# Keys, values and an energy gate of two attention layers made in earlier stages, and one reordering of the dense experts

**Trace summary.** One profiled execution on the slowest core, in us unless ns is written; L12 is line 12 of the kernel. 1 busy time (PEld: TensorE's weight loads), 2 busy tenths in 40 slices (PEclk: granted clock), 3 DMA queues, 4 the chain that ended last, 5 costly groups with the idle time before them and its releaser, 6 DMA issues. The chain is left out here.

```text
span 1320.2 us, 22141 instructions
## 1 busy us (share of the span) xinstructions
PE 1160.1 (88%) x7702; PEld 830.3 (63%) x7702; DVE 893.1 (68%) x1720; ACT 705.2 (53%) x1295; POOL 424.8 (32%) x458
## 2 busy tenths in 40 slices
PE   4999999879999928999699799975999999899977
PEld 3878787657777714554565455654677677546655
DVE  3687778578888883332578844655888888845646
ACT  3766666357877733232366434543555555345545
POOL 3423233223343350000245515641222232235521
PEclk8999999879999967999699979995999999999969
DMA  5000000011010000000000000001000000000001
GB/s 171 2 1 1 1 1 2 0 35 33 16 32 0 1 10 1 1 0 1 18 13 18 10 11 1 2 6 47 17 18 17 17 17 0 13 1 2 2 17 32
DMA packets 16600, 19.59 MB, mean 15 GB/s; under 512 B 6784, under 2 KB 12800, under 8 KB 16512
## 3 DMA queue, kind: packets, MB, share of 16 engines
q1 hardware_dynamic: 15792, 16.25, 4.3%
q10 hardware_dynamic: 720, 2.16, 0.5%
HBM read 17.36 MB, written 1.05 MB: 14 GB/s over the span
## 5 line engine op out<-in xcount | busy, mean ns | idle before, releaser
L1043 DVE TENSOR_TENSOR f_h_lo<-f_h,f_h_hi 128x512 fp32r<-128x512 f32 x128 | 124.6, 973 | 21.5 <-ACT f_h_hi L976 18.4
L674 DVE TENSOR_TENSOR f_h_lo<-f_h,f_h_hi 128x512 fp32r<-128x512 f32 x144 | 118.3, 862 | 25.5 <-ACT f_h_hi L653 25.1
L1893 DVE TENSOR_REDUCE a_top<-psum 128x8 f32<-128x1024 f32 x64 | 78.4, 1225 | 79.2 <-PE psum L1647 79.2
L968 ACT ACTIVATE f_silu<-psum 128x512 f32<-128x512 f32 x128 | 75.9, 593 | 85.1 <-PE psum L69 85.0
L644 ACT ACTIVATE f_h<-psum,f_bias 128x512 f32<-128x512 f32 x144 | 97.6, 687 | 38.2 <-PE psum L69 37.8
L67 PE MATMUL psum<-f_h_hi,f_w_hi 128*128 128x512 f32 (+1 forms) x272 | 109.7, 403 | 5.2 <-DVE f_h_lo L1043 4.5
L1786 ACT ACTIVATE a_probs_t<-psum 128x1024 f32<-128x1024 f32 x64 | 65.5, 1024 | 79.1 <-PE psum L1663 79.1
L2061 POOL TENSOR_TENSOR a_probs<-a_probs,a_rden 128x1024 f32<-128x1024 f32 x32 | 60.8, 1901 | 145.4 <-DVE a_rden L2374 145.4
L68 PE MATMUL psum<-f_h_lo,f_w_hi 128*128 128x512 f32 (+1 forms) x272 | 107.0, 394 | 0.0
L69 PE MATMUL psum<-f_h_hi,f_w_lo 128*128 128x512 f32 (+1 forms) x272 | 106.2, 391 | 0.0
L1036 DVE TENSOR_TENSOR f_h<-f_silu,psum 128x512 f32<-128x512 f32 x128 | 87.3, 683 | 25.5 <-ACT f_silu L968 24.0
(11 more groups left out here) (316 smaller groups left out, 3074.9 us busy)
## 6 DMA issues: line engine op xcount, KB each, us to landing
f_raw<-in_f_w SPq DMA_DIRECT2D x9, 514.5 KB, 3.6
f_raw<-in_f_w SPq DMA_DIRECT2D x8, 544.0 KB, 3.5
a_qk<-in_a_w ACTq DMA_DIRECT2D x4, 512.0 KB, 7.2
f_raw<-in_f_w SPq DMA_DIRECT2D x8, 192.0 KB, 2.3
x_rows<-in_x SPq DMA_DIRECT2D x4, 256.0 KB, 9.4
ctxt<-in_ctx_t SPq DMA_DIRECT2D x4, 256.0 KB, 9.1
out_x<-x_rows SPq DMA_DIRECT2D x1, 1024.0 KB, 5.1
a_probs_t<-in_pick_expert SPq DMA_DIRECT2D x1, 512.0 KB, 3.6
```

What stands on the lines that cost most here:

```text
L674: dve.tensor_tensor(m.h_lo[q][:, h], m.h[q][:, h], m.h_hi[q][:, h].bitcast(F32), ALU.subtract).then_inc(s[f"h_lo{q}"], 1)
L968: act.activation(m.silu[k % 2][0:size, :], bank(g, 2 * (k % 2))[0:size, :], ACT.Silu).then_inc(s["silu"], 1)
L1043: dve.tensor_tensor(m.h_lo[q][0:size, h], m.h[q][0:size, h], m.h_hi[q][0:size, h].bitcast(F32), ALU.subtract).then_inc(s[f"h_lo{q}"], 1)
L1893: dve.tensor_reduce(top[b % 2][:, h * 2 * HG:(h + 1) * 2 * HG], bank(g, S_BANK, 2).rearrange("p (h t) -> p h t", t=S), AX.X, ALU.max, nega ...
```

**Starting point.**

| what | value |
|---|---|
| median of 3 runs | 1323.54 us |
| the profiled execution | 1322.1 us, span 1320.2 us |
| PE, DVE, ACT, POOL busy | 88%, 68%, 53%, 32% |
| mean granted PE clock | 0.93 |
| stage a1, its 128 steps | about 505 to 625 us of the span |
| stage a2 | about 756 to 888 us |
| stage f2 | about 888 to 1147 us |
| stage a3 | about 1147 to 1267 us |
| stage f3 | about 1267 to 1315 us |

**Computes.**

```python
x = x + L0_xattn(_layernorm(x), ctx_1024, ctx_1024, mask, ...)   # stage a0
x = x + L0_ffn(_layernorm(x), ...)                               # f0: 8 dense experts, ReLU, gated by a router
x = x + L1_xattn(_layernorm(x), ctx_1024, ctx_1024, ...)         # a1: recurrence over 128 steps
x = x + L1_ffn(_layernorm(x), ...)                               # f1
x = x + L2_xattn(_layernorm(x), ctx_1024, ctx_1024, ctxb, ...)   # a2: attention with an energy gate
x = x + L2_ffn(_layernorm(x), ...)                               # f2: 8 gated experts
x = x + L3_xattn(_layernorm(x), ctx_1024, ctx_1024, ...)         # a3: attention
x = x + L3_ffn(_layernorm(x), ...)                               # f3: 1 dense expert

# L1, one step of the recurrence
state = tanh((gate * state + (1.0 - gate) * inp) @ A.T + inp @ Bm.T)

# L2 attention (L3 is the same without energy and gate)
Q, K, V = q_x @ Wq + bq, k_x @ Wk + bk, v_x @ Wv + bv            # per head of 8 numbers
energy = abs(energy_coeffs).mean(-1)
energy = energy / (energy.max(-1, keepdims=True) + 1e-08)
gate = (energy > 0.1) * 0.9 + 0.1                                # one number per key
out = softmax((Q @ K.T / sqrt(8)) * gate[:, None, None, :]) @ V
```

**Modification.** The weights, biases and results of a2's and a3's keys and values move to memory that outlives a stage (`g.a2_w`, `g.a2_bias`, `g.rows`, `g.r`). In the recurrence, eight steps each make the values of two sequences, a few make the energy gate, eight spread the gate over the partitions and eight make the keys; those steps run this work in place of the three filler matmuls (the eight that spread keep one). In the opening of f2's experts PE makes a3's keys ahead of the turning of the gates and a3's values around the first two widenings; ACT and DVE take them out of PSUM. Stages a2 and a3 then open with the normalization alone. In f0 and f3, PE makes the first product of the second chunk ahead of the turning of the gates, and DVE splits the first hidden chunk ahead of copying the turned gates.

```diff
@@ dense experts (f0, f3): PE
+    def opening(ep, last):
+        body(ep, last, raised=1)
     up(0, 0, 0)
+    up(0, 0, 1)
     turn_gates_tensor(pe, g, r)
-    over_experts_loop(pe, n_experts, body)
+    over_experts_loop(pe, n_experts, body, opening)
@@ dense experts: DVE
     router_vector(dve, g, r, kind, where)
+    split_lo(0, 0, 0)
     turn_gates_vector(dve, g, r)
-    split_lo(0, 0, 0)
@@ gated experts, f2 alone: PE
+    def next_keys(c):
+        if c == 0:
+            pe.wait_ge(aside["w"], 16)
+            pe.wait_ge(n.sem["lo_ready"], NCH)
+        pe.matmul(bank(g, c), g.a2_w[:, WK:WK + D], g.ctxt[:, c * CH:(c + 1) * CH], start=True, stop=True).then_inc(aside["k_mm"], 1)
+    def next_values(c):
+        if c >= 2:
+            pe.wait_ge(aside["k_out"], c + 1)
+        for b in range(c * TPC, (c + 1) * TPC):
+            last = pe.matmul(next_values_bank(g, c)[:, (b - c * TPC) * S:(b - c * TPC + 1) * S], g.ctxt[:, b * S:(b + 1) * S],
+                             g.a2_w[:, WV:WV + D], start=True, stop=True)
+        last.then_inc(aside["v_mm"], 1)
     if m.gate_input:
+        for c in range(NCH):
+            next_keys(c)
         turn_gates_tensor(pe, g, r)
+        next_values(0)
+        next_values(1)
         widen(0, 0, 0)
         widen(0, 0, 1)
+        next_values(2)
+        next_values(3)
+        pe.wait_ge(aside["k_out"], NCH)
+        pe.wait_ge(aside["v_out"], NCH)
         up(0, 0, 0)
@@ gated experts, f2 alone: ACT
         router_scalar(act, r, kind)
+        act.wait_ge(aside["bias"], 16)
+        for c in range(NCH):
+            act.wait_ge(aside["k_mm"], c + 1)
+            act.activation(g.rows[:, c * CH:(c + 1) * CH], bank(g, c), ACT.Identity, bias=g.a2_bias[:, 1:2]).then_inc(aside["k_out"], 1)
         input_hi(0, 0, 0)
@@ gated experts, f2 alone: DVE
         gate_input(0, 0, 0)
+        dve.wait_ge(aside["bv"], 16)
+        for c in range(NCH):
+            dve.wait_ge(aside["v_mm"], c + 1)
...
+            dve.tensor_tensor(out, next_values_bank(g, c).rearrange("p (t h c) -> p t h c", h=HEADS, c=DH),
+                              g.a3_bv[:, :].rearrange("p (h c) -> p h c", c=DH).unsqueeze(1).to_broadcast([128, TPC, HEADS, DH]),
+                              ALU.add).then_inc(aside["v_out"], 1)
@@ the recurrence
+        VALUES_AT, ENERGY_AT, TURN_ENERGY_AT = (18, 20, 24, 28, 30, 50, 52, 56), (54, 61, 62, 63, 66, 68, 70), 60
+        SPREAD_AT, KEYS_AT = (82, 84, 88, 92, 94, 97, 99, 101), (103, 105, 107, 109, 111, 113, 115, 117)
+        def aside(j):
+            return bank(g, IN_BANK if j % 2 else GATE_BANK)[:, 0:2 * S]
@@ the recurrence: DVE
+            def values_out(j):
+                dve.wait_ge(e.sem["v_mm"], j + 1)
...
+            def keys_out(j):
+                dve.wait_ge(e.sem["k_mm"], j + 1)
+                dve.wait_ge(e.sem["wide"], j + 1)
+                dve.scalar_tensor_tensor(out=pair_of_tiles(e.keys, j), in0=aside(j), scalar=g.a2_bias[:, 1:2],
+                                         in1=pair_of_tiles(e.wide, j), op0=ALU.add, op1=ALU.mult).then_inc(e.sem["k_out"], 1)
...
+                if piece(t - 1, VALUES_AT) is not None:
+                    values_out(piece(t - 1, VALUES_AT))
+                if piece(t, ENERGY_AT) is not None:
+                    energy(piece(t, ENERGY_AT))
+                if piece(t - 1, KEYS_AT) is not None:
+                    keys_out(piece(t - 1, KEYS_AT))
@@ the recurrence: ACT
+            def wide(j):
+                act.wait_ge(e.sem["spread"], j + 1)
+                act.activation(pair_of_tiles(e.wide, j), aside(j), ACT.Copy).then_inc(e.sem["wide"], 1)
...
+                if piece(t - 1, SPREAD_AT) is not None:
+                    wide(piece(t - 1, SPREAD_AT))
@@ the recurrence: PE
+            def values(j):
+                if j >= 2:
+                    pe.wait_ge(e.sem["v_out"], j - 1)
+                for i in range(2):
+                    b = 2 * j + i
+                    last = pe.matmul(aside(j)[:, i * S:(i + 1) * S], g.ctxt[:, b * S:(b + 1) * S],
+                                     g.a2_w[:, WV:WV + D], start=True, stop=True)
+                last.then_inc(e.sem["v_mm"], 1)
...
+            def keys(j):
...
+                pe.matmul(aside(j), g.a2_w[:, WK:WK + D], pair_of_tiles(g.ctxt, j), start=True, stop=True).then_inc(e.sem["k_mm"], 1)
...
+                elif piece(t, VALUES_AT) is not None:
+                    inputs_drained(t)
+                    values(piece(t, VALUES_AT))
+                elif t == TURN_ENERGY_AT:
+                    turn_energy()
+                elif piece(t, SPREAD_AT) is not None:
+                    inputs_drained(t)
+                    spread(piece(t, SPREAD_AT))
+                    keep_up(1)
+                elif piece(t, KEYS_AT) is not None:
+                    keys(piece(t, KEYS_AT))
                 else:
                     keep_up(3)
@@ stages a2 and a3: PE
-            pe.wait_ge(s["raw"], 16)
             for c in range(NCH):
-                pe.matmul(bank(g, 4 + c), wt[:, WK:WK + D], chunk(g.ctxt, c), start=True, stop=True).then_inc(s["k_mm"], 1)
-            if gated:
...
-            for c in range(NCH):
-                if gated:
-                    pe.wait_ge(e.sem["wide"], c + 1)
-                for j in range(TPC):
-                    last = pe.matmul(seq(bank(g, c), j), seq(g.ctxt, c * TPC + j), wt[:, WV:WV + D], start=True, stop=True)
-                last.then_inc(s["v_mm"], 1)
-            for c in range(NCH):
-                pe.wait_ge(s["v_out"], c + 1)
                 pe.wait_ge(n.sem["rows_act"], (c + 1) * TPC // 2)
                 pe.wait_ge(n.sem["rows_dve"], (c + 1) * TPC // 2)
@@ stages a2 and a3: DVE
-            for c in range(NCH):
-                values_out(c)
-            if gated:
-                for c in range(NCH):
-                    keys_out(c)
```

More of the change, by code:

```diff
@@ L304, in router_alloc @@
     m.gate3 = sb(nc, ctx, p + "gate3", B * NB3 * E, BF16)
-    m.wide = [sb(nc, ctx, f"{p}gate_wide{i}", CH) for i in range(2)]
+    m.wide = [sb(nc, ctx, f"{p}gate_wide{i}", CH) for i in range(2)] if wide else None
     m.sem = sems(nc, p + "rt_", "loaded w_hi w_lo logits step diff expd gate3 turned copied wide wide_used copied0 copied1")
@@ L518, in turn, with over_experts_loop @@
     return ep * NCH + (i * (NCH // 2) + c // 2)
-def over_experts_loop(eng, n_experts, body):
+def over_experts_loop(eng, n_experts, body, opening=None):
     if n_experts > 2:
-        with eng.Fori(0, n_experts // 2 - 1) as ep:
+        if opening:
+            opening(0, False)
+        with eng.Fori(1 if opening else 0, n_experts // 2 - 1) as ep:
             body(ep, False)
@@ L527, in over_experts_loop @@
     else:
-        body(0, True)
+        (opening or body)(0, True)
 def load_expert_weights(sp, s, raw, dram, n_experts, first_is_loaded=False):
@@ L617, in down, with body @@
         last.then_inc(s[f"down{q}"], 1)
-    def body(ep, last):
+    def body(ep, last, raised=0):
         steps = steps_of(ep, n_experts)
         for step in steps:
-            if not (last and step == steps[-1]):
+            if not (last and step == steps[-1]) and not (raised and step == steps[0]):
                 up(*next_step(*step))
@@ L753, in stage_l0_ffn @@
         n, z, r, a = Bag(), Bag(), g.f0_router, add_alloc(nc, ctx, p)
+        r.wide = [sb(nc, ctx, f"{p}gate_wide{i}", CH) for i in range(2)]
         n.hi, n.lo, n.rows, n.sem = g.x_hi, g.x_lo, g.rows, None
@@ L896, in gated_alloc, with next_values_bank, gated_tensor @@
     return m
-def gated_tensor(pe, g, n, r, m):
+def next_values_bank(g, c):
+    return bank(g, OUT0 + c if c < 2 else c)
+def gated_tensor(pe, g, n, r, m, aside):
     s, nb = m.sem, m.nb
@@ L1215, in stage_l1_recurrence @@
         gs = [sb(nc, ctx, f"{p}gs{i}", B) for i in range(2)]
+        e = Bag()
+        e.raw, e.bv = sb(nc, ctx, p + "e_raw", B * 32), sb(nc, ctx, p + "e_bv", D)
+        e.rows = sb(nc, ctx, p + "e_rows", B)
+        e.cols, e.gate = sb(nc, ctx, p + "e_cols", S, rows=B), sb(nc, ctx, p + "e_gate", S, rows=B)
+        e.top, e.rtop = sb(nc, ctx, p + "e_top", 1, rows=B), sb(nc, ctx, p + "e_rtop", 1, rows=B)
+        e.wide, e.keys, e.values = ret, g.rows, g.r
+        e.sem = sems(nc, p + "e_", "w bias bv raw ones rows turned step gate spread wide k_mm k_out v_mm v_out")
         part_hi, part_lo = n.hi, n.lo
@@ L1226, in stage_l1_recurrence, with pair_of_tiles, piece @@
         ST_HI, ST_LO, OUT_MM, OUT = 22, 23, 25, 27
+        VALUES_AT, ENERGY_AT, TURN_ENERGY_AT = (18, 20, 24, 28, 30, 50, 52, 56), (54, 61, 62, 63, 66, 68, 70), 60
+        SPREAD_AT, KEYS_AT = (82, 84, 88, 92, 94, 97, 99, 101), (103, 105, 107, 109, 111, 113, 115, 117)
+        def pair_of_tiles(a, j):
+            return a[:, j * 2 * S:(j + 1) * 2 * S]
+        def aside(j):
+            return bank(g, IN_BANK if j % 2 else GATE_BANK)[:, 0:2 * S]
+        def piece(t, at):
+            return at.index(t) if t in at else None
```

(110 more changed lines are left out.)

50 lines of the change are left out of this document (25 added, 25 removed).

**After the run.** Run time went down by 0.78%.

The changed kernel takes 1312.74 us (median of 4 runs, 1312.01 to 1313.80) beside 1321.95 us for the kernel before (4 runs): a ratio of 0.9922, with a 95% interval of 0.9902 to 0.9943. The forecast was 1304.5 us, 1299 to 1311.

| stage | before, us | after, us | difference | forecast |
|---|---|---|---|---|
| a0 | 271.1 | 272.6 | +1.5 | 0 |
| f0 | 211.1 | 209.7 | -1.4 | -1.0 |
| a1, the recurrence | 151.0 | 155.9 | +4.9 | +1.0 |
| f1 | 122.7 | 122.7 | 0.0 | 0 |
| a2 | 131.9 | 119.8 | -12.1 | -15.5 |

The account below looks back on a forecast made before the run. The openings of a2 (30.5 us) and a3 (19.0 us), where nothing of the sequence loop can start, were taken as the cost to cut; -15.5 - 4.0 + 1.5 + 1.0 - 2.0 = -19.0 us gave 1304.5 us, range 1299 to 1311.

Parts of the forecast that it names:

- a gain of 19.0 us: Whole kernel: -15.5 (a2), -4.0 (a3), +1.5 (f2), +1.0 (recurrence), -2.0 (f0 and f3) sum to -19.0 us.
- first scores about 15 us into either stage: Openings of a2 and a3: normalization and the chain to queries stay, so openings of 30.5 and 19.0 us shrink to this.
- The saving of 4.0 us in a3: Opening of a3: taking keys, values and gate out shortens its 19.0 us to about 15, saving 4.0 us.
- 1 us lost: Recurrence (a1): pieces fit into DVE's idle 0.70 us per step and replace PE's fillers; 1 us lost over some thirty steps.
- the forecast's own rival: Recurrence: PE's clock falls from step 18, some 100 steps take 1.20 us, adding 32 us (1336.5 us); chance of slower 0.03.
- a piece of about 0.35 us fits into a step: Recurrence: a 256-column piece, about 0.35 us, fits into the 0.70 us DVE idles in a 0.88 us step.
- replaces fillers: Recurrence: PE's piece of the moved work takes the place of filler matmuls; part of the 1 us lost.
- 1.5 us lost: f2: four value copies on DVE (2.47 us) precede the first expert product, partly hidden, with PE warmer; 1.5 us lost.
- the warmer PE: f2: PE comes warmer to its experts because of the added work; no separate size, counted within the 1.5 us lost.
- about 1 us gained in each: f0 and f3: the first split no longer waits behind two gate copies of 1.28 us; about 1 us gained per stage.

**Why the prediction was wrong.**

**What made the time.** The kernel became 0.8% faster (a ratio of 0.9922), because a2 no longer makes keys, values and gate in its opening: its first scores come 18.3 us into the stage instead of 30.6, and the stage takes 12.1 us less. f2 added 2.1 us and f0 1.4. The recurrence gave 4.9 us back, and a3, which was to gain 4.0, lost 0.6. The forecast of a gain of 19.0 us was twice too large for two reasons, each shown by a run.

**The openings of a2 and a3: "first scores about 15 us into either stage" failed.** They came at 18.3 and 18.7 us. The sum took 11.1 us up to DVE's last normalized rows, 3.3 us from the last turning (PE's transposing of the rows) to the first scores and 0.5 us for PE's clock; the 4.6 us between those rows and that turning it put at nothing, without a reason. In a3 they are 4.6 us after the change as before it, and the gain stops there: in the list of ACT (ScalarE) the copy of the first turned chunk stands behind the normalized rows of all four, so queries and further turnings run only when the rows are done. Before, in a3, PE made keys and values in that wait; with these gone it stands idle 3.5 us. So the removed work had been off the critical path in a3, and taking it away was worth nothing. With ACT's copies put between the rows, and nothing else changed, the 4.6 us in a3 shrank to 0.2, the first scores came at 14.5 and 13.9 us into a2 and a3, and a2 and a3 took 3.9 and 4.8 us less. The size of 15 us was right for that order; the step that failed was not reading in which order ACT does what is left. The saving of 4.0 us in a3 was counted besides from 19.0 us, a stretch that begins 0.7 us ahead of the stage. The Trainium skill, PSUM — Partial Sum Buffer, section "Engine vs sequencer instructions", calls ScalarE's queue strict FIFO; the trace agrees, with the first turned chunk ready at 1143.6 us and its copy at 1148.44.

Two smaller things also stood in the openings. GpSimd's first key tiles run beside DVE's last rows, which then take 1.40 us instead of 0.60; with them moved behind, the first scores came 0.6 and 1.2 us earlier. And PE was at the lower clock for much of the opening (mean granted 0.63), which the forecast had named.

**The recurrence: "1 us lost" failed, by a short form of the forecast's own rival.** Stage a1 took 4.9 us more. PE's granted clock fell from step 95 to step 104, which took 14.0 us instead of 8.9; most steps behind one that spreads the gate were 0.15 us longer even at the full clock. The forecast had a fall of the clock as its way to a slower kernel, from step 18 on and by missing fillers. Missing fillers alone did not do it: the pieces for values and keys, with no fillers at all in their steps, cost nothing but 0.1 us in step 18. The fall came in the steps that spread the gate, whose matmuls read 16 rows, between matmuls of 128, beside a single filler. With 128 rows in them, and with the same single filler, the fall and the extra 0.15 us were both gone and the stage took 150.3 us, less than before the change. Three fillers with 16 rows kept the clock up as well, but left no room: 154.6 us. So it took both, the 16 rows and the missing fillers. The idea that a piece of about 0.35 us fits into a step was right, and "replaces fillers" was wrong for one form of it. The Trainium skill, TensorEngine Tiling (Array Packing), section "Key Properties", says that a change of tiling mode drains the engine. It does not say that a matmul of 16 rows is such a change; the trace shows 0.19 us more from one step's matmul to the next with 16 rows, and no run here shows why.

**f2: "1.5 us lost" had the wrong sign.** The value copies nearly hid behind the splitting of the gated input (the last copy ended at 913.28 us, the split at 912.97), the first expert product started 32.7 us into the stage instead of 33.0, and it started at the full clock instead of the lower: from there to the stage's end it took 225.2 instead of 226.9 us. The forecast named the warmer PE and set no size for it. The kernel before with only those matmuls added, their results unused, shows the same speed behind the first product (224.9 us); its product started 1.0 us later, and what is left, 1.0 us in f2, is too little to show in its time (ratio 1.0001, 0.9990 to 1.0011).

**f0 and f3: "about 1 us gained in each" held in f0, by another path, and failed in f3.** f0 took 209.7 us instead of 211.1. The forecast's reason was that the first split on DVE no longer waits behind the copies of the gates. But PE had not waited for that split before: its first piece was done by about 284.0 us, and the matmul that reads it came at 285.15, behind PE's own products. What went was PE's wait of 1.16 us for the gates, which the first product of the second chunk now fills. So the size in f0 is luck; no run takes the two reorderings apart. In f3 PE had no such wait: it reached the product that reads the split 24.5 us into the stage as before, and the stage changed by 0.2 us.

**What closes the sum.** With ACT's order and the 128-row matmuls together, the result still the reference's, the kernel took 1300.05 us (ratio to before 0.984, 0.982 to 0.986). Against before, a1 is then 1.7 us shorter (0.9 of it in the 128 steps), a2 15.9 and a3 4.1, beside forecasts of +1.0, -15.5 and -4.0. These two causes are the larger part of what the forecast lacked.

**What stays open.** Why the clock falls at step 95 in some executions and at step 102 in another, with the same code, is not shown; neither is how the 16 rows bring the fall about.

**What to carry to other kernels.**

When work is taken out of a stage, read every engine's list for what is left, in its order: a wait that the removed work used to cover becomes the path, and the gain ends at whatever holds the stage next, however long the removed work was. A sum made of a start and a tail has to account for the time between them too. Where small matmuls are put between others, try them with the same number of rows as their neighbours: here rows of zeros, beside the same order on ACT, brought the kernel from 1304.6 to 1300.05 us. A recorded busy share does not tell whether PE is at its full clock: read the granted clock of each stretch beside it.

**What the runs showed of the hardware that had not been expected.**

- Four matmuls on 16 rows between matmuls on 128 rows lengthened the way from one step's matmul to the next from 0.94 to 1.13 us, though each was recorded at the same 0.27 us. The Trainium skill, TensorE: Matmul & The Clock Gate, section "LDWEIGHTS (loading the stationary operand)", says that a weight load takes as long with few rows as with many; the loads agree (0.52 and 0.53 us for four), and the difference lies around them.
- The mean granted clock was 0.72 and 0.64 in stretches in which PE was recorded busy 9.00 of 9.00 and 12.00 of 12.00 us; with 128-row matmuls in the same places it stayed at 1.00 with PE busy 8.94 of 9.00.
- DVE's small operations beside a GpSimd product took 0.99 instead of 0.16 us and 1.40 instead of 0.60.
